# Order of work at the changes of stage in a kernel of LoRA, int4 FFN and residual

## The chip, the core and the metric

One core of a Trainium2 chip runs one program. The metric is the time on the device in microseconds (us); the kernel before takes 1628.03 us (median of 3 runs, 1625.7 to 1629.33).

## The reference

For 8 sequences of 256 tokens, x has 1024 columns:

```
c   = x @ W.T + b + 2 * (x @ A[slot]) @ B[slot]      # rank 16, one slot of 32 per sequence
g,u = c @ dequant(gate).T, c @ dequant(up).T         # 2752 rows, int4 codes, scale and zero per 64
out = x + (silu(g) * u) @ dequant(down).T
```

All in float32. Gate, up and down come as codes with two nibbles per value; the weight is (nibble - zero) * scale.

## The kernel before

**Numbers.** Every float32 operand is split into a high part, rounded by ScalarE to fp32r, and a low part (value less high part), made by VectorE ("low"). A product is three matmuls: high x high, high x low, low x high. So each operand costs one ScalarE copy (`round_*`) and one VectorE subtraction (`low_*`) before TensorE may use it.

**Halves and c.** The 8 sequences are worked in two halves (h) of four; a half is two column groups (n) of 512 tokens. For each n TensorE makes c in eight tiles of 128 rows ("units" u = 0 to 7 for n = 0, 8 to 15 for n = 1): 24 matmuls of 512 columns with a tile of W (`wT`, staged in `raw` and `zz`), and two narrow ones for the adapters (`lora_out`). During units 0 and 8 it also multiplies x by A (`lora_in`). B is loaded into `t2f` as eight copies of its 16 rows, by sixteen requests of 16 rows each (`load_b`, L231).

**Gate and up.** A half's products follow Strassen's scheme as Winograd has it: of a 2 x 2 block product seven are computed instead of eight. Blocks of c are B11, B21 (n = 0) and B22 (n = 1, lower tiles); T1 = c of n = 1, upper tiles, less B11; T2 = lower tiles less T1; T3 = T2 less B11; T4 = B21 less T2. They lie in `T`. Weights come in ten pairs (j) of code tiles (`guq`, zeros and scales `gusz`), from which VectorE makes A11, A12, A21, A22 (`weights`, three operations of 1024 columns each) and four sums S1 to S4 (`sums`, `sum_s4`). Each of the seven is rounded and subtracted into a ring `Wr` of five slots, and TensorE makes two products (g = 0, 1; 12 matmuls each) of it: A11, S1, S2, A12, S3, S4, A22. PSUM banks A, B, C and E hold them; S2 starts from a copy of bank A (`take_seed_b`, ScalarE), S3 from one of bank B (`take_seed_c`), A22 waits for a join of banks C and E on VectorE. Gated results h = silu(g) * u go to DRAM (`hsp`). The rest of the 2752 rows is a last, mixed set of eleven products (X1, P1, P5, X3, P6, X2, P2, P7, X4, P3, P4), at the end of which the next half's (or the down stage's) first operands are prepared.

**Down.** Four passes of 24 steps. A step takes a tile of h (`load_h`, three buffers) and a tile of down weights (made by VectorE from codes `dq` and zeros and scales `dsz`, `down_weights`; these rows are repeated from four source rows by one broadcast request, L257). VectorE adds the residual x (`load_residual`) when a pass ends.

**What sets the order.** Each engine's list is written out by hand, and semaphores say what waits. All transfers are asked for by SP, one after another, in one list: a request whose wait isn't met holds up all behind it. The lists that matter here: SP's at the start of a half (x, W, adapters A and B, then the first two code tiles, then units 6 and up); ScalarE's and VectorE's for n = 1, where VectorE per tile makes T1 or T2 and, in between, the first pair's weights and sums; and the ends of the halves.

L681 is VectorE's subtraction, L409 ScalarE's copy; both are helpers' lines and serve all operands. L1085 to L1087 are the matmuls of c, L1113 to L1115 those of the pairs, L1228 to L1231 those of down.

Of the kernel before, what the change touches and what calls it, by code (L numbers as in the profile page):

```python
# [10 lines left out]
ds = bass.ds  # L11
# [36 lines left out]
A11, S1, S2, A12, S3, S4, A22 = range(OPS)  # L48
LAST = ("X1", "P1", "P5", "X3", "P6", "X2", "P2", "P7", "X4", "P3", "P4")
# [6 lines left out]
HALF_UNITS = 2 * KT  # L56

# [13 lines left out]
def product(h, j, s, g):  # L71

    return h * HALF_PRODUCTS + j * 2 * OPS + s * 2 + g + 1

# [5 lines left out]
def op_no(h, j, i):  # L80

    i = LAST_ORDER.index(i) if j == PAIRS else i
    return h * HALF_OPS + j * OPS + i + 1
# [14 lines left out]
def build(nc, xT, idx, wT, bias, loraA, loraB, guq, gusz, dq, dsz, hsp, out):  # L98
    ctx = ExitStack()
    with ctx:  # L100
# [39 lines left out]
        lh_hi, c_hi, t_hi, o_hi = sem("lh_hi"), sem("c_hi"), sem("t_hi"), sem("o_hi")  # L140
# [9 lines left out]
        summed, t_half, t_made = sem("summed"), sem("t_half"), sem("t_made")  # L150
        joined, hf_done, evicted = sem("joined"), sem("hf_done"), sem("evicted")
# [23 lines left out]
        def x_stage(n, c):  # L175

            return (c, 0, 1) if n == 0 else (4 + c % 2, c // 2, 2)

# [36 lines left out]
        def _(sp):  # L215
# [4 lines left out]
            def load_w(h, u):  # L220
                sp.dma_start(w_raw(u), wT[u % KT, :, :]).then_inc(w_in[w_stage(u)], 16)
# [53 lines left out]
            for h in range(HALVES):  # L275
# [17 lines left out]
                load_x(h, 1, 1)  # L293
                sp.wait_ge(a_lo, h * 2 + 1)
# [11 lines left out]
                for t in range(2):  # L306
                    load_gate_up(t, t)
# [34 lines left out]
                if h == 0:  # L342
                    for c in range(4):
                        load_x(1, 0, c)
                else:
                    for t in range(H_RAW):
                        load_h(t)
                    sp.wait_ge(d_scaled, down_tiles(0))
                    load_down(2)
                for e in range(2):  # L350
                    store_h(h, PAIRS, e)
                if h == 1:
                    sp.wait_ge(d_scaled, down_tiles(1))
                    load_down(3)
                for e in range(2, 4):
                    store_h(h, PAIRS, e)
# [46 lines left out]
        def _(act):  # L403
# [26 lines left out]
            def round_b(h, n):  # L430
                act.wait_ge(b_in, (h * 2 + n + 1) * 16 * 2 * (P // R))
# [13 lines left out]
            def evac(h, n, m):  # L445

                act.wait_ge(c_mm, unit(h, n, m) + 1)
                s = (B11, B21)[m // MB] if n == 0 else B22
                act.activation(t_part(s, 0, (m % MB) * NT, (m % MB + 1) * NT), ps[:, COND_BANKS[m % 4], :],
                               ACT.Identity, bias=bcol[:, m:m + 1]).then_inc(c_hi, 1)  # L450

            def round_t(h, i, s, q0, q1, src):

                act.wait_ge(t_made, h * 12 + i + 1)
                copy(t_part(s, 0, q0, q1), src, t_hi)

            def round_op(h, j, i):

                a, c, d, e, f5 = roles(j)
                if j < PAIRS:  # L460
                    q = j * OPS + i
# [5 lines left out]
                    else:  # L467
                        act.wait_ge(p_mm, product(h, (q - RING) // OPS, (q - RING) % OPS, 1))
# [32 lines left out]
            def take_seed_b(h, j, g, name=None):  # L501

                act.wait_ge(p_mm, last(h, name) if name else product(h, j, 0, g))
                if j > 0:
                    act.wait_ge(joined, h * (PAIRS * 4 + 2) + j * 4)
                else:
                    act.wait_ge(c_lo, (h + 1) * HALF_UNITS)
# [57 lines left out]
            for h in range(HALVES):  # L565
# [12 lines left out]
                for m in range(KT):  # L578
                    if KT + m + 2 < HALF_UNITS:
                        round_unit(h, KT + m + 2)  # L580
                    if m < MB:
                        round_t(h, m, T1, m * NT, (m + 1) * NT, sg[m % 2])
                    else:
                        evac(h, 1, m)
                        k = m - MB
                        round_t(h, m, T2, k * NT, (k + 1) * NT, t2f[:, k * NT:(k + 1) * NT])
                    if m >= 5:
                        round_op(h, 0, m - 5)
                round_op(h, 0, 3)
                round_op(h, 0, 4)  # L590
                act.wait_ge(c_mm, (h + 1) * HALF_UNITS)
                for q in range(2):
                    round_t(h, KT + q, T3, q * D, (q + 1) * D, zz[:, 4 + 2 * q:6 + 2 * q, :].rearrange("p s n -> p (s n)"))
                for j in range(PAIRS):
# [4 lines left out]
                    take_seed_b(h, j, 0)  # L599
                    take_seed_b(h, j, 1)  # L600
                    round_op(h, j, 5)
                    if j == 0:
                        for q in range(2):
                            round_t(h, KT + 2 + q, T4, q * D, (q + 1) * D, t2f[:, q * D:(q + 1) * D])
                    take_e(h, j, 0)
                    take_e(h, j, 1)
                    round_op(h, j, 6)
                    take_seed_c(h, j, 0)
                    take_seed_c(h, j, 1)
                    if j + 1 < PAIRS:  # L610
                        round_op(h, j + 1, 0)
                        gate_psum(h, j, 0, BANK_A[0], 3)
# [23 lines left out]
                else:  # L636
                    round_wd(0)
                take_e(h, PAIRS, 0, "P5")
                if h == 0:
                    act.wait_ge(p_mm, last(0, "X3"))  # L640
                    round_x(1, 0, 0)
                    round_x(1, 0, 1)
                else:
                    round_wd(1)
                    round_h(0)
                take_seed_c(h, PAIRS, 0, "P6")
                if h == 0:
                    round_x(1, 0, 2)
                    round_x(1, 0, 3)
                else:  # L650
                    round_wd(2)
# [10 lines left out]
                gate_mixed(h, 1, "X4")  # L662
                act.wait_ge(joined, (h + 1) * (PAIRS * 4 + 2))
# [15 lines left out]
        def _(dve):  # L679
# [28 lines left out]
            def low_c(h, n, m, done):  # L708

                dve.wait_ge(c_hi, h * 12 + (n * 4 + m) + 1)  # L710
                s = (B11, B21)[m // MB] if n == 0 else B22
                q0, q1 = (m % MB) * NT, (m % MB + 1) * NT
                i = dve.scalar_tensor_tensor(t_part(s, 1, q0, q1), ps[:, COND_BANKS[m % 4], :], bcol[:, m:m + 1],
                                             f(t_part(s, 0, q0, q1)), op0=ALU.add, op1=ALU.subtract)
                if done:
                    i.then_inc(c_lo, 1)

            def t_tile(h, m, dst, minus):

                q0, q1 = (m % MB) * NT, (m % MB + 1) * NT  # L720
                dve.scalar_tensor_tensor(dst, ps[:, COND_BANKS[m % 4], :], bcol[:, m:m + 1], f(t_part(minus, 0, q0, q1)),
                                         op0=ALU.add, op1=ALU.subtract).then_inc(t_half, 1)
                dve.wait_ge(t_half, h * 12 + m + 1)
                dve.tensor_tensor(dst, dst, f(t_part(minus, 1, q0, q1)), ALU.subtract).then_inc(t_made, 1)

            def low_t(h, i, s, q0, q1, src, done):
# [575 lines left out]
```

## Time and profile before

| | |
|---|---|
| median of 3 runs | 1628.03 us |
| profiled execution: time, span | 1624.17 us, 1622.4 us |
| TensorE busy | 1528.7 us (94%) |
| VectorE busy | 1032.5 us (64%) |
| ScalarE busy | 492.7 us (30%) |
| mean granted TensorE clock | 0.974 |

The profile is of one execution; its time (1624.17 us) is a little over its span, which runs from the first to the last instruction. Busy shares are means over stages that have different limits.

### The profile page before, as it was taken

To read this page: it belongs to the slowest core of one execution; us is meant where nothing else is said; L and a number is where in the kernel's file an instruction comes from. 1 tells how busy PE (TensorE), PEld (TensorE's weight loads), DVE (VectorE), ACT (ScalarE), POOL (GpSimd) and SP (SyncE) were. 2 spreads that over 40 slices of the span, in tenths; PEclk is the share of its full clock that TensorE was granted. 3 is DMA by queue.
4 is the path that set the end of the run, shared out by engine and by line. 5 is a ranking of instruction groups with operands and counts; after the bars stand their busy time and mean duration, and the time that the engine had idled before them with its cause. 6 is when DMAs were issued, how large, how long until landed. Compare 5 with 4: busy or idle time off the path is not lost.

```text
span 1622.4 us, 16800 instructions
## 1 busy us (share of the span) xinstructions
PE 1528.7 (94%) x6686; PEld 1258.9 (78%) x6686; DVE 1032.5 (64%) x1138; ACT 492.7 (30%) x638; POOL 1.4 (0%) x6
## 2 busy tenths in 40 slices
PE   8896899999999899969999999997799999999998
PEld 6775688888888677748888888885688788888887
DVE  4388888788777235898787877855567574323222
ACT  4334233333333333233333333332232132221210
POOL 0000000000000000000000000000000000000000
PEclk9998999999999999989999999997899999999999
DMA  6520122222220462202222222132665663622631
GB/s 201 156 72 20 65 71 79 71 66 69 83 70 29 126 195 92 65 26 90 67 66 71 72 65 65 65 92 81 215 192 161 234 192 98 240 90 80 219 97 53
DMA packets 57918, 168.88 MB, mean 104 GB/s; under 512 B 7152, under 2 KB 8176, under 8 KB 56816
## 3 DMA queue, kind: packets, MB, share of 16 engines
q1 hardware_dynamic: 57840, 167.80, 31.7%
q8 instruction: 53, 0.87, 0.2%
q14 instruction: 25, 0.20, 0.0%
HBM read 136.84 MB, written 30.93 MB: 103 GB/s over the span
## 4 chain that ended last, share of the span: by engine, by line
PE 41%; DMA 9%; DVE 3%; SPq 1%; ACT 0%; issue 0%; DVEq 0%; ACTq 0%
PE ps L1113 7%; PE ps L1114 7%; PE ps L1115 7%; PE ps L1228 7%; PE ps L1231 7%; PE ps L1230 6%; DMA buf<-hsp 6%; DMA t2f<-dsz 3%; DVE Wr L681 1%; DVE buf L895 1%; DVE zz L915 0%; ACT Wr L409 0%; DVE buf L897 0%; DVE T L681 0%; DMA outT<-zz 0%
## 5 line engine op out<-in xcount | busy, mean ns | idle before, releaser
L1113 PE MATMUL ps<-T,Wr 128*128 128x512 f32 x1208 | 476.3, 394 | 47.7 <-ACT ps L409 27.0
L1114 PE MATMUL ps<-T,Wr 128*128 128x512 f32 x1208 | 474.9, 393 | 0.0
L1115 PE MATMUL ps<-T,Wr 128*128 128x512 f32 x1208 | 474.2, 393 | 0.0
L681 DVE TENSOR_TENSOR Wr<-buf,Wr 128x1024 fp32r<-128x1024 f32 (+2 forms) x244 | 290.3, 1192 | 256.5 <-ACT Wr L409 256.2
L409 ACT ACTIVATE Wr<-buf 128x1024 fp32r<-128x1024 f32 (+2 forms) x244 | 251.0, 1033 | 566.7 <-PE ps L1115 228.4
L1113 PEld LDWEIGHTS ps<-T,Wr 128*128 128x128 f32 x1208 | 229.9, 190 | 99.0 <-issue 39.0
L1228 PE MATMUL ps<-Wr,T 128*128 128x512 f32 x704 | 277.6, 394 | 19.5 <-DVE Wr L681 9.5
L1231 PE MATMUL ps<-Wr,T 128*128 128x512 f32 x704 | 276.3, 392 | 0.0
L1115 PEld LDWEIGHTS ps<-T,Wr 128*128 128x128 f32 x1208 | 229.8, 190 | 48.1
L1114 PEld LDWEIGHTS ps<-T,Wr 128*128 128x128 f32 x1208 | 229.9, 190 | 47.8
L1230 PE MATMUL ps<-Wr,T 128*128 128x512 f32 x672 | 264.0, 393 | 0.0
L1228 PEld LDWEIGHTS ps<-Wr,T 128*128 128x128 f32 x704 | 133.9, 190 | 50.0 <-DVE Wr L681 15.0
L1231 PEld LDWEIGHTS ps<-Wr,T 128*128 128x128 f32 x704 | 133.8, 190 | 28.3
L1230 PEld LDWEIGHTS ps<-Wr,T 128*128 128x128 f32 x672 | 127.9, 190 | 26.4
L1085 PE MATMUL ps<-T,Wr 128*128 128x512 f32 x256 | 102.7, 401 | 16.2 <-DVE Wr L681 16.2
L751 DVE TENSOR_TENSOR buf<-buf,sz 128x1024 f32<-128x1024 int32 (+1 forms) x88 | 105.7, 1201 | 3.1
L753 DVE TENSOR_TENSOR buf<-buf,sz 128x1024 f32<-128x1024 f32 (+1 forms) x88 | 105.6, 1200 | 3.0
L786 DVE TENSOR_TENSOR buf<-buf 128x1024 f32<-128x1024 f32 (+1 forms) x88 | 101.2, 1173 | 1.6
L1086 PE MATMUL ps<-T,Wr 128*128 128x512 f32 x256 | 101.8, 398 | 0.0
L1087 PE MATMUL ps<-T,Wr 128*128 128x512 f32 x256 | 101.4, 396 | 0.0
L409 ACT ACTIVATE ps<-ps 128x512 f32<-128x512 f32 x86 | 49.7, 581 | 136.3 <-PE ps L1115 136.3
L855 DVE TENSOR_TENSOR zz<-ps,zz 128x512 f32<-128x512 f32 x80 | 53.1, 685 | 40.4 <-PE ps L1115 40.4
(61 smaller groups left out, 853.6 us busy)
## 6 DMA issues: line engine op xcount, KB each, us to landing
buf<-hsp SPq DMA_DIRECT2D x84, 512.0 KB, 7.9
raw<-guq SPq DMA_DIRECT2D x44, 512.0 KB, 3.9
hsp<-zz SPq DMA_DIRECT2D x84, 256.0 KB, 2.4
zz<-wT SPq DMA_DIRECT2D x28, 512.0 KB, 3.7
t2f<-dsz SPq DMA_DIRECT2D x24, 512.0 KB
sz<-gusz SPq DMA_DIRECT2D x44, 256.0 KB, 4.4
zz<-xT SPq DMA_DIRECT2D x8, 1024.0 KB, 6.4
outT<-zz SPq DMA_DIRECT2D x16, 512.0 KB, 3.0
```

The lines of the kernel that those rows point to most:

```text
L409: act.activation(dst, src, ACT.Copy).then_inc(done, 1)
L681: dve.tensor_tensor(dst, src, f(high), ALU.subtract).then_inc(done, 1)
L751: dve.tensor_tensor(shape(dst), shape(q), zeros, ALU.subtract).then_inc(centered, 1)
L753: dve.tensor_tensor(shape(dst), shape(dst), scales, ALU.mult).then_inc(scaled, 1)
L1085: pe.matmul(o, wh, xh, start=(k == 0), stop=False)
L1086: pe.matmul(o, wh, xl, start=False, stop=False)
L1113: pe.matmul(o, wh, th, start=(first and k == 0), stop=False, skip_group_check=True)
L1114: pe.matmul(o, wh, tl, start=False, stop=False, skip_group_check=True)
L1115: i = pe.matmul(o, wl, th, start=False, stop=(k == MB - 1), skip_group_check=True)
L1228: pe.matmul(o, wh, hh, start=(k == 0), stop=False)
L1230: pe.matmul(o, wh, hl, start=False, stop=False)
L1231: i = pe.matmul(o, wl, hh, start=False, stop=(k == KS - 1))
```

## The change

1. **Transfers.** Each load of B is two requests instead of sixteen, each a broadcast of the 16 rows with the eight copies as its leading dimension. The first two code tiles are asked for after the first x of n = 1 rather than after the second B. At the end, scale tiles 2 and 3 are asked for before h(0) to h(2). The first residual goes from before the down loop into steps 8 and 12 of pass 0.
2. **First pair.** Its weights 0 to 2 and its sums are made during n = 0. Its products run in the order A11, S1, A12, S2, S3, S4, A22.
3. **Tiles of c in pairs.** For n = 1 the tiles come as 0, 4, 1, 5, 2, 6, 3, 7. T1 of a tile and T2 of its partner follow each other; T2 is then one operation (from PSUM, bias and T1 as float32) where it was two. T3 and T4 are made piece by piece as soon as their tiles are there.
4. **Seeds and joins.** The first pair's seeds of bank B are taken right after the last tile, before T3 is rounded. Its first gate, its joins and its second T4 piece change places.
5. **Ends of halves.** ScalarE takes the seeds of P6 before it rounds the next half's x, and rounds x later; at the very end four down tiles are made before the first mixed h, and h(0) to h(2) are rounded between later steps.

The core of the diff:

```
+FIRST = (A11, S1, A12, S2, S3, S4, A22)
+TILES = (tuple(range(KT)), tuple(m for k in range(MB) for m in (k, k + MB)))
...
             def load_b(h, n):
                 for b in range(2):
-                    for r in range(0, P, R):
-                        sp.dma_start(t2f[r:r + R, b * D:(b + 1) * D], loraB[ds(adapters[h][n * 2 + b], 1), :, :]
-                                     .rearrange("s p n -> (s p) n")).then_inc(b_in, 16)
+                    sp.dma_start(t2f[:, b * D:(b + 1) * D], loraB[ds(adapters[h][n * 2 + b], 1), :, :]
+                                 .broadcast_to([P // R, R, D])).then_inc(b_in, 16)
...
                 load_x(h, 1, 1)
+                for t in range(2):
+                    sp.wait_ge(u_lo, unit(h, 0, t) + 1)
+                    load_gate_up(t, t)
                 sp.wait_ge(a_lo, h * 2 + 1)
...
                 load_b(h, 1)
-                for t in range(2):
-                    load_gate_up(t, t)
...
                 else:
+                    for i in range(2):
+                        sp.wait_ge(d_scaled, down_tiles(i))
+                        load_down(i + 2)
                     for t in range(H_RAW):
                         load_h(t)
-                    sp.wait_ge(d_scaled, down_tiles(0))
-                    load_down(2)
-                for e in range(2):
-                    store_h(h, PAIRS, e)
-                if h == 1:
-                    sp.wait_ge(d_scaled, down_tiles(1))
-                    load_down(3)
-                for e in range(2, 4):
+                for e in range(4):
                     store_h(h, PAIRS, e)
...
-            for n in range(2):
-                load_residual(0, n)
...
+                    if p == 0 and k in (8, 12):
+                        load_residual(0, k // 12)
@@ ScalarE, n = 1 @@
+                for i in range(KT):
+                    if KT + i + 2 < HALF_UNITS:
+                        round_unit(h, KT + i + 2)
+                    if i == 0:
+                        round_op(h, 0, A11)
+                    if i == KT - 2:
+                        round_op(h, 0, S1)
+                    if i % 2 == 1:
+                        evac(h, 1, i)
+                    if i == KT - 1:
+                        round_op(h, 0, A12)
+                    round_t(h, i)
+                round_op(h, 0, S2)
+                for g in range(2):
+                    take_seed_b(h, 0, g)
                 for q in range(2):
+                    round_late(h, T3, q)
+                round_op(h, 0, S3)
@@ ScalarE, end of a half @@
                 take_e(h, PAIRS, 0, "P5")
-                if h == 0:
-                    act.wait_ge(p_mm, last(0, "X3"))
-                    round_x(1, 0, 0)
-                    round_x(1, 0, 1)
...
                 take_seed_c(h, PAIRS, 0, "P6")
...
                 if h == 0:
+                    round_x(1, 0, 0)
                     round_unit(1, 0)
+                    round_x(1, 0, 1)
+                else:
+                    round_h(0)
+                    round_wd(4)
                     round_h(1)
-                    round_wd(4)
                     round_wd(5)
@@ VectorE, n = 0 @@
+                    if m in (2, 4, 5):
+                        weights(h, 0, (2, 4, 5).index(m))
...
+                    if m == KT - 1:
+                        sums(h, 0)
@@ VectorE, n = 1 @@
+                    if i == 0:
+                        low_op(h, 0, A11)
+                    if i > 0:
+                        low_t(h, i - 1)
+                    if i == 3:
+                        weights(h, 0, 3)
+                    elif i == MB:
+                        make_t3(h, 0)
+                    elif i == MB + 1:
+                        make_t4(h, 0)
+                    elif i == KT - 2:
+                        low_op(h, 0, S1)
+                    elif i == KT - 1:
+                        low_op(h, 0, A12)
+                        sum_s4(h, 0)
+                    if i % 2 == 0:
+                        make_t1(h, i)
                     else:
+                        low_c(h, 1, i, False)
+                        make_t2(h, i)
+                low_t(h, KT - 1)
+                low_op(h, 0, S2)
+                make_t3(h, 1)
                 for q in range(2):
+                    low_late(h, T3, q)
+                low_op(h, 0, S3)
+                make_t4(h, 1)
@@ VectorE, end of h = 1 @@
+                    for w in range(4):
                         low_wd(w)
+                        if w < 3:
+                            down_weights(w + 2)
                 hidden_mixed(h, 0)
...
+                    low_h(0)
+                    down_weights(5)
+                    low_wd(4)
+                join_last(h, BANK_C[0], "P7", tt[0], joined)
+                if h == 1:
+                    down_weights(6)
+                hidden_mixed(h, 1)
+                if h == 1:
+                    low_h(1)
@@ TensorE, pairs @@
+                            elif s == A12 and j == 0:
+                                pe.wait_ge(seed_b, h * (PAIRS * 2 + 2) + g + 1)
```

`make_t2` is one VectorE operation, `t_raw(i) = PSUM + bias - t_raw(i - 1)`; `make_t3` and `make_t4` are two each on 1024 columns.

## Rows read from the trace of the kernel before

**Rows 1.** The page, part 1: busy us, share of the span, instructions.

```profile
PE 1528.7 (94%) x6686; PEld 1258.9 (78%) x6686; DVE 1032.5 (64%) x1138; ACT 492.7 (30%) x638; POOL 1.4 (0%) x6
```

**Rows 2.** Table by stretches: length; busy (count) PE, PEld, DVE, ACT, POOL; clock; DMA.

```profile
54.00:64.00 10.00, 5.01 (x16) 3.87 (x15) 5.15 (x6) 4.95 (x7) 0.00 (x0) 0.83 0.60 189
88.00:186.00 98.00, 77.73 (x327) 62.96 (x327) 89.20 (x95) 32.42 (x42) 0.00 (x0) 0.91 0.18 62
190.00:540.00 350.00, 350.00 (x1546) 289.82 (x1545) 267.61 (x282) 117.35 (x159) 0.00 (x0) 1.00 0.20 67
547.00:559.00 12.00, 5.87 (x18) 4.35 (x17) 5.65 (x6) 7.19 (x9) 0.00 (x0) 0.72 0.52 172
604.00:617.00 13.00, 6.05 (x19) 4.75 (x18) 5.39 (x7) 5.46 (x7) 0.00 (x0) 0.74 0.63 193
641.00:739.00 98.00, 77.85 (x326) 62.98 (x325) 89.09 (x95) 32.41 (x42) 0.00 (x0) 0.91 0.19 61
1108.00:1160.00 52.00, 32.22 (x105) 24.52 (x104) 21.81 (x34) 7.70 (x11) 0.00 (x0) 0.74 0.46 145
```

**Rows 3.** Timeline, TensorE: start, us, what [idle before <- its releaser].

```profile
59.86 0.56 PE L1085 MATMUL ps<-T,Wr 128*128 128x512 f32 x1 [4.99 <-DVE Wr L681]
...
148.54 0.76 PE L1113 MATMUL ps<-T,Wr 128*128 128x512 f32 x1 [10.44 <-ACT ps L409]
...
1113.31 0.76 PE L1113 MATMUL ps<-T,Wr 128*128 128x512 f32 x1 [4.37 <-DVE zz L874]
...
1153.85 0.80 PE L1228 MATMUL ps<-Wr,T 128*128 128x512 f32 x1 [9.27 <-DVE Wr L681]
```

**Rows 4.** Timeline, ScalarE, first copies after two long waits.

```profile
57.40 1.06 ACT L409 ACTIVATE Wr<-zz 128x1024 fp32r<-128x1024 f32 x1 [12.25 <-DMA zz<-wT]
...
551.31 2.24 ACT L409 ACTIVATE T<-buf 128x1024 fp32r<-128x1024 f32 x2 [11.22 <-DMA buf<-xT]
```

**Rows 5.** Timeline, SP: requests for adapters, scale rows and h.

```profile
41.17 7.31 SPq L231 DMA_DIRECT2D t2f<-loraB  x16
...
1079.77 0.64 SPq L257 DMA_DIRECT2D t2f<-dsz  x1
...
1115.15 0.59 SPq L257 DMA_DIRECT2D t2f<-dsz  x1
...
1133.76 0.43 SPq L269 DMA_DIRECT2D buf<-hsp  x1
```

**Rows 6.** Timeline, VectorE, end of the second half.

```profile
1123.27 0.43 DVE L893 TENSOR_SCALAR buf<-raw 128x512 int32<-128x512 int32 x1 [7.93 <-DMA t2f<-dsz]
...
1129.74 0.68 DVE L836 TENSOR_TENSOR zz<-ps,zz 128x512 f32<-128x512 f32 x1
...
1150.78 0.43 DVE L893 TENSOR_SCALAR buf<-raw 128x512 int32<-128x512 int32 x1 [19.76 <-DMA t2f<-dsz]
```

**Rows 7.** Table by stretches, while only scale rows are moved.

```profile
1097.00:1104.00 7.00, 7.00 (x32) 5.81 (x31) 5.92 (x9) 4.42 (x8) 0.00 (x0) 1.00 0.26 105
```

**Rows 8.** Timeline, VectorE, n = 1: starts in a run of operations.

```profile
92.41 0.74 DVE L721 SCALAR_TENSOR_TENSOR zz<-ps,bcol,T 128x512 f32<-128x512 f32 x1
...
93.79 0.69 DVE L747 TENSOR_SCALAR buf<-raw 128x1024 int32<-128x1024 int32 x1
...
96.92 0.68 DVE L681 TENSOR_TENSOR T<-zz,T 128x512 fp32r<-128x512 f32 x1
...
97.52 1.22 DVE L681 TENSOR_TENSOR Wr<-zz,Wr 128x1024 fp32r<-128x1024 f32 x1
...
98.65 0.75 DVE L721 SCALAR_TENSOR_TENSOR zz<-ps,bcol,T 128x512 f32<-128x512 f32 x1
...
113.19 3.61 DVE L786 TENSOR_TENSOR buf<-buf 128x1024 f32<-128x1024 f32 x3
```

**Rows 9.** Timeline, all engines: a tile is rounded, then the next unit.

```profile
89.65 0.63 ACT L409 ACTIVATE T<-zz 128x512 fp32r<-128x512 f32 x1 [4.15 <-DVE zz L724]
...
91.27 1.22 DVE L681 TENSOR_TENSOR Wr<-zz,Wr 128x1024 fp32r<-128x1024 f32 x1 [0.25 <-ACT Wr L409]
```

More of the change, by code:

```diff
@@ L68, in unit, with place, product_at, product @@
     return h * HALF_UNITS + n * KT + m
-def product(h, j, s, g):
+def place(j, i):
+    return FIRST.index(i) if j == 0 else i
+def product_at(h, j, s, g):
     return h * HALF_PRODUCTS + j * 2 * OPS + s * 2 + g + 1
+def product(h, j, i, g):
+    return product_at(h, j, place(j, i), g)
 def last(h, name):
@@ L598, in _ @@
                         round_op(h, j, 4)
-                    take_seed_b(h, j, 0)
-                    take_seed_b(h, j, 1)
+                    if j > 0:
+                        take_seed_b(h, j, 0)
+                        take_seed_b(h, j, 1)
                     round_op(h, j, 5)
                     if j == 0:
-                        for q in range(2):
-                            round_t(h, KT + 2 + q, T4, q * D, (q + 1) * D, t2f[:, q * D:(q + 1) * D])
+                        round_late(h, T4, 0)
                     take_e(h, j, 0)
@@ new lines, in make_t2, with low_t @@
+            def make_t2(h, i):
+                k = i // 2
+                dve.wait_ge(c_mm, unit(h, 1, i) + 1)
+                dve.wait_ge(t_made, h * KT + i)
+                dve.scalar_tensor_tensor(t_raw(i), ps[:, COND_BANKS[i % 4], :], bcol[:, MB + k:MB + k + 1], t_raw(i - 1),
+                                         op0=ALU.add, op1=ALU.subtract).then_inc(t_made, 1)
+            def low_t(h, i):
+                k = i // 2
+                s = (T1, T2)[i % 2]
+                dve.wait_ge(t_hi, h * KT + i + 1)
+                low(t_part(s, 1, k * NT, (k + 1) * NT), t_raw(i), t_part(s, 0, k * NT, (k + 1) * NT), c_lo)
@@ L972, in _ @@
                         last_weights(h, 1)
-                    if j == 0:
-                        t4_piece(h, 0)
-                        t4_piece(h, 1)
                     low_op(h, j, 5)
                     if j == 0:
-                        for q in range(2):
-                            low_t(h, KT + 2 + q, T4, q * D, (q + 1) * D, t2f[:, q * D:(q + 1) * D], late_lo)
+                        low_late(h, T4, 0)
                     if j + 1 < PAIRS:
                         weights(h, j + 1, 1)
+                        if j == 0:
+                            low_late(h, T4, 1)
                         low_op(h, j, 6)
+                        if j == 0:
+                            hidden_psum(h, j, 0, BANK_A[1], 3)
+                            join(h, j, 1)
                         weights(h, j + 1, 2)
@@ L1016, in _ @@
                     low_a(1, 0)
-                    for c in range(4):
-                        low_x(1, 0, c)
                 else:
@@ L1150, in t_ready @@
                     elif s in (T1, T2, B22):
-                        pe.wait_ge(c_lo, unit(h, 1, (KT, MB)[s == T1]))
+                        pe.wait_ge(c_lo, unit(h, 1, (KT, KT - 1)[s == T1]))
                     else:
@@ L1155, in _ @@
                 for j in range(PAIRS):
-                    for s in range(OPS):
-                        q = j * OPS + s
-                        slot = OP_SLOT[q % RING]
+                    for at, s in enumerate(FIRST if j == 0 else range(OPS)):
+                        slot = OP_SLOT[(j * OPS + at) % RING]
                         for g in range(2):
```

220 lines of the change are left out of this document (104 added, 116 removed).

## The prediction

> **What bounds the kernel now.** The page first: TensorE is busy for 94% of the span [rows 1], so a reordering can win only where TensorE waits, and I looked for those places. The table by stretches prices them. In the quiet stretch from 190 to 540 us TensorE starts 1546 matmuls in 350 us, 0.2264 us each, at a granted clock of 1.00 [rows 2]. A stretch that holds n matmuls therefore needs 0.2264 n; what is over is the price of its stall, lower clock included. By that rule [rows 2]: 54 to 64: 10 - 16 x 0.2264 = 6.4 us; 88 to 186: 98 - 327 x 0.2264 = 24.0; 547 to 559: 7.9; 604 to 617: 8.7; 641 to 739: 24.2; 1108 to 1160: 28.2. Together 99.4 us. (Some matmuls are narrower, so 6.4, 8.7 and 24 are a little low.) All lie at changes of stage, and the granted clock there is 0.72 to 0.91.
>
> The TensorE rows and those of its suppliers name the causes. Before S2 of the first pair TensorE waits 10.44 us for a seed copy on ScalarE [rows 3], and in that stretch VectorE is busy for 89.2 of 98 us: VectorE is what is late. At 57.40 ScalarE had waited 12.25 us for a unit of W [rows 4], whose request stands on SP behind sixteen adapter requests that take 7.31 us to issue, until 48.5 [rows 5], and behind four for code tiles. At 551.31 ScalarE had waited 11.22 us for x of the second half [rows 4], and the seed for P7 stands behind that wait. At the end TensorE waits 4.37 us for a join and 9.27 us for h [rows 3], and VectorE 7.93 and 19.76 us for scale rows [rows 6].
>
> **Adapters, and code tiles asked for earlier.** Sixteen requests (7.31 us) become two; a broadcast request takes 0.59 us to issue [rows 5], so 1.2 us. Unit 6 of W, asked for at 48.5 and four requests of some 0.6 us before, so at about 50.9, goes out at about 42.4. What goes ahead of it in the queues? The x chunk and the two adapter transfers. Here a row decides: the scale rows, repeated from four source rows, leave the sixteen engines 0.26 busy at 105 GB/s [rows 7], so four engines carry them, and such a 512 KB transfer is used 8.1 us after its request (1115.15 to 1123.27) [rows 5, 6]. The adapters are repeated eight times; on eight engines two of them load each engine with as much as one scale transfer, so I take 8.1 us: landed by 49.7, unit 6 some 1.3 us later (a quarter of 512 KB / 105 GB/s), then a copy and a subtraction (1.1 + 1.2 us): 53.3, against 54.9 when TensorE wants it (59.86 less its 4.99 us of waiting [rows 3]). If spread over sixteen engines it lands earlier, which gains nothing more; if it is slower by half, the stall is 2 to 3 us. I take 0: gain 6.4 and 8.7. The moved code tiles stand on SP ahead of the second A adapters and unit 4; unit 4 waits there for unit 2's low part anyway. The same cut lets x of the second half go out some 6 us earlier at the change of half, while its rounding moves behind the seed, so nothing between P5 and P7 waits for a transfer: 7.7 of the 7.9 us.
>
> The Trainium skill, page "DMA: Bandwidth & Descriptors", section "Rules for kernel authors", says that a leading zero-stride broadcast of c copies confines a transfer to at most c engines; it speaks against this edit, and the row of the scale transfer agrees (four groups, 0.26 of sixteen engines). By the page the adapters use eight of sixteen engines, by a full spread all; the sum is the same in both cases as long as the cover of unit 6 holds, and its loss is the first rival.
>
> **First weights and sums moved, tiles in pairs.** Weights of 1024 columns cost VectorE 3.13 us (93.79 to 96.92), three sums 3.6, a 512 subtraction 0.60 (96.92 to 97.52), a 1024 one 1.13 (97.52 to 98.65), a T tile of two operations 1.38 (92.41 to 93.79) [rows 8]; a piece of T3 or T4 is two 1024 operations, 2.3. Three weights and the sums, 13.0 us, go to the first pass over x, where each unit of 5.7 us asks VectorE for two 1024 operations and one of 512, some 3 us. They land between the subtractions of units 4 to 10, and by the same prices each unit's own subtraction stays 0.7 to 2 us ahead of TensorE. Cost there 0; if the cover fails, one weights, 3 us.
>
> For the new order I walked VectorE from the first T tile to the low part of A11 of pair 1. Its work: four T1 tiles 5.5; four T2 tiles, now one operation each, 3.0; eight subtractions of T 4.8; four of B22 2.6; five units 5.7; weights of A12 3.1; T3 and T4, four pieces, 9.2; eleven 1024 subtractions (S1, A12, S2, S3, S4, A22, four of T3 and T4, A11 of pair 1) 12.4; S4's sum 1.2; three weights and sums of pair 1, 13.0; one gated product and two joins 1.9. That is 62.4 us. Added to it is the ping-pong: a tile is made, ScalarE rounds it, then the next unit, and only then VectorE goes on: 91.27 less 89.65 = 1.62 us [rows 9], five times, and, estimated, 4.5 us of shorter ones at tiles 5 to 7: 12.6. Sum 75. TensorE's own work over the same stretch is six units of 24 matmuls (5.43) and two narrow ones, 5.7 each, and fourteen products of 12 (2.72): 72.3. So VectorE still ends last, by about 3 us: some 0.7 at the last unit and 2.3 before A11 of pair 1 (its subtraction stands behind weights and sums on VectorE). I charge no clock for waits that short. S1 and A12 pulled ahead of S2 are what covers the seeds: S1's 5.4 us. Both bounds: VectorE 3 us faster, remainder 0; 5 us slower by handovers, remainder 8. I take 3: gain 21.0 and 21.2. The lag is paid back afterwards: VectorE is busy for 267.6 of 350 us in the pairs [rows 2].
>
> **The end.** The scale tiles 2 and 3 now go ahead of h(0) on SP and wait for VectorE's codes. Scale rows 0 asked for at 1079.77 [rows 5]: used at 1087.9 (8.1 us), rows 1 at 1093.0 (5.1 more). A down tile is three half-width operations, about 1.9 us (0.43 for the first against 0.69 at full width [rows 6, 8]). Tiles 0, 1 done 1091.6, rows 2 asked 1092.0, used 1100.2; tiles 2, 3 done 1097.4, rows 3 asked 1097.8, used 1105.9; h(0) behind them on those four engines 1.3 us: 1107.2. Rounding 1.1, subtraction 1.2, tile 5 1.9, a half subtraction 0.7, the join for P4 0.7: 1112.8, much as before (1113.31 [rows 3]). Then tile 6, mixed h, h(1), join, gate, gated, tile-5 subtraction, tile 7, h(2), gated: about 10.3 us, 1123.1 where it was 1130.4 (1129.74 + 0.68 [rows 6]). The store and the first h request took 3.3 us with two residual requests between (1133.76 [rows 5]); now 2.7: 1125.8. Scale rows 4 follow at 1126.7, behind 1.3 us of h: used at 1136.1; tile 8 and h(3) 1.9 + 1.2: TensorE starts step 3 at 1139.3 instead of 1153.85: gain 14.5. If h(0) overtakes the scale rows, the join comes 5 us earlier: 19.5; if scale rows take half as long again: 8. Each residual, 1 MB, now falls into the steps of pass 0, about 2.6 us on all engines each; h is ahead of TensorE by several us there, but the queue is full, so I charge 1 us (0 to 5).
>
> **Sum.** 6.4 + 8.7 + 21.0 + 21.2 + 7.7 + 14.5 - 1 = 78.5 us. The profiled execution took 1624.17 us (span 1622.4): 1545.7. The median of before, 1628.03, stands 3.9 above it: 1549.5, so 1549.
>
> **Rivals.** (1) The adapters stay the bound: on eight engines with x and units beside them they come 3 us later than taken, in both halves, with 2 us of clock each. For it: VectorE and ScalarE waits on broadcast rows [rows 6]. Against: 1.6 us of slack. 1559. (2) The pairs of tiles stay bound by VectorE: remainder 8 instead of 3 in each half, and the seed late enough to lower the clock, 2 us each. For it: VectorE 89.2 of 98 busy; against: 13 us taken out. 1563. (3) The end gains only 6: h(0) behind two scale transfers, a wait of VectorE moved rather than removed. 1558. (4) All slacks hold and h(0) comes early: 1538. (5) Slower than before: the lag at A11 of pair 1 isn't paid back, and each of the 20 changes of pair costs what VectorE's order leaves. At 2.3 us each that is 46 back, 1595; it ends above 1628 from 3.9 us a pair. Against it: 82 us of idle VectorE in 350 [rows 2]. That the moves do nothing has no support: three waits named above are broken by order alone.
>
> **Chances.** Forecast (1541 to 1556) 0.45; rival 1 0.12, 2 0.16, 3 0.13, 4 0.10, 5 0.04. Two sizes together would reach 1572. The range 1533 to 1571 leaves out rival 5 and combinations. Faster than before by over 0.2%, about what a measurement here can tell, 0.95; within it 0.01; slower 0.04.
>
> **What would show it.** No TensorE wait for W at unit 6 in either half; the two adapter requests side by side on SP; TensorE gaps under 3 us between the last unit and A11 of pair 1, none of 10 before S2; none before P7; in the down stage a wait at P4 of about 4 us that stays, none at the last two banks of step 0, and about 4 us at step 3 on scale rows. Wrong if a wait over 5 us stands at A12 or A22 of the first pair, or if pass 0 stalls on h at steps 15 to 18, behind the residuals.

## The result, and the profile after

The changed kernel took **1581.81 us** in the median of 4 runs (1579.27 to 1583.32), the kernel before 1628.41 beside it (now also 4 runs); the ratio is 0.9715, 95% interval 0.9698 to 0.9732. So it is faster by 46.6 us, where 78.5 had been predicted, and its time lies above the predicted range. The profiled execution took 1581.56 us with a span of 1579.8.

First the page, part 1, as [rows 1]: TensorE does the same 6686 matmuls, and its share rises from 94% to 96%.

```profile
PE 1522.3 (96%) x6686; PEld 1254.8 (79%) x6686; DVE 1024.1 (65%) x1130; ACT 490.8 (31%) x638; POOL 1.4 (0%) x6
```

Then the table by stretches of the changed kernel, as [rows 2]: length; busy time (count) of PE, PEld, DVE, ACT, POOL; granted clock; DMA share and GB/s. Here is every stretch that the prediction priced or that newly costs something, and three (16 to 18, 20 to 29, 1054 to 1058) whose rates are wanted below.

```profile
16.00:18.00 2.00, 2.00 (x8) 1.73 (x7) 0.30 (x1) 1.17 (x2) 0.00 (x0) 0.50 1.03 397
20.00:29.00 9.00, 9.00 (x51) 7.68 (x50) 1.43 (x2) 1.06 (x1) 0.00 (x0) 1.00 1.03 179
29.00:43.00 14.00, 8.87 (x32) 6.82 (x31) 8.02 (x8) 8.03 (x12) 0.00 (x0) 0.76 0.80 247
59.00:71.00 12.00, 8.32 (x27) 6.55 (x26) 6.87 (x7) 4.81 (x7) 0.00 (x0) 0.72 0.34 106
88.00:186.00 98.00, 95.38 (x430) 78.66 (x429) 81.78 (x88) 40.53 (x57) 0.00 (x0) 1.00 0.20 65
538.00:551.00 13.00, 9.60 (x37) 7.42 (x36) 8.40 (x10) 8.54 (x10) 0.00 (x0) 0.87 0.30 114
585.00:598.00 13.00, 8.66 (x30) 6.84 (x29) 7.35 (x8) 5.46 (x7) 0.00 (x0) 0.74 0.33 103
641.00:739.00 98.00, 94.53 (x417) 77.40 (x416) 91.30 (x96) 37.95 (x51) 0.00 (x0) 1.00 0.18 60
1054.00:1058.00 4.00, 4.00 (x19) 3.34 (x18) 3.79 (x7) 1.46 (x3) 0.00 (x0) 1.00 0.25 98
1066.00:1119.00 53.00, 37.49 (x147) 29.74 (x146) 27.92 (x40) 12.54 (x17) 0.00 (x0) 0.84 0.46 136
1174.00:1184.00 10.00, 8.05 (x29) 6.16 (x28) 3.96 (x6) 1.58 (x2) 0.00 (x0) 0.83 0.49 157
1211.00:1225.00 14.00, 7.32 (x21) 5.51 (x21) 11.37 (x17) 2.59 (x3) 0.00 (x0) 0.76 0.42 167
```

The end of the first down pass had a price before, too; its stretch in the kernel before:

```profile
1254.00:1268.00 14.00, 10.27 (x40) 8.07 (x39) 10.92 (x16) 2.53 (x3) 0.00 (x0) 0.88 0.42 168
```

By the prediction's rule (length less 0.2264 us for each matmul) the prices compare so:

| stretch | before | after | gain predicted | gain measured |
|---|---|---|---|---|
| first adapters, 29 to 43 | not listed | 6.8 | 0 | -6.8 |
| unit 6 of W, first half | 6.4 | 5.9 | 6.4 | 0.5 |
| first pair, first half | 24.0 | 0.6 | 21.0 | 23.4 |
| change of half | 7.9 | 4.6 | 7.7 | 3.3 |
| unit 6 of W, second half | 8.7 | 6.2 | 8.7 | 2.5 |
| first pair, second half | 24.2 | 3.6 | 21.2 | 20.6 |
| end, up to step 3 | 28.2 | 19.7 | 14.5 | 8.5 |
| inside pass 0 (1174 to 1184) | - | 3.4 | -1 (whole pass) | -3.4 |
| end of pass 0 | 4.9 | 9.2 | | -4.3 |

The measured column sums to 44.3 us; the two profiled executions differ by 42.6. The 34 us that are missing do not lie in the first pair, which gave 44.0 us in its two halves where 42.2 were forecast, but wherever something waits for a transfer.

Line numbers of the changed kernel are others: L714 is VectorE's subtraction, L430 ScalarE's copy, L933 the join, L976 the addition of the residual at a pass's end; L1159 to L1166 are the matmuls of c, L1187 those of the pairs, L1303 those of down. In the experiments they shift by a few lines. The timeline of TensorE shows the waits of these stretches, as [rows 3] (start, length, [idle before <- releaser]). The long one before S2, a seed copy on ScalarE, is gone. At 35.96 and 65.43 TensorE waits for VectorE's part of the adapters and of unit 6; at 170.33 for A11 of pair 1, 2.01 us where the prediction had 2.3; at 545.03 and 1077.49 for the join ahead of P7 and P4; at 1104.73 for step 3; at 1219.47 for the end of the first down pass.

```profile
35.96 1.19 PE L1166 MATMUL ps<-lh,Wr 128*128 128x256 f32 x4 [5.13 <-DVE lh L737]
...
65.43 0.77 PE L1159 MATMUL ps<-T,Wr 128*128 128x512 f32 x1 [3.68 <-DVE Wr L714]
...
170.33 0.50 PE L1187 MATMUL ps<-T,Wr 128*128 128x512 f32 x1 [2.01 <-DVE Wr L714]
...
545.03 0.47 PE L1187 MATMUL ps<-T,Wr 128*128 128x512 f32 x1 [3.40 <-DVE zz L933]
...
1077.49 0.77 PE L1187 MATMUL ps<-T,Wr 128*128 128x512 f32 x1 [9.76 <-DVE zz L933]
...
1104.73 0.79 PE L1303 MATMUL ps<-Wr,T 128*128 128x512 f32 x1 [5.63 <-DVE Wr L714]
...
1219.47 0.76 PE L1303 MATMUL ps<-Wr,T 128*128 128x512 f32 x1 [6.68 <-DVE zz L976]
```

Behind each of these but the one at 170.33 stands a transfer; at 1219.47 it is h, for which ScalarE had waited 6.53 us at 1212.69. ScalarE's timeline, as [rows 4]:

```profile
30.81 1.91 ACT L430 ACTIVATE Wr<-t2f 128x2048 fp32r<-128x2048 f32 x1 [9.58 <-DMA t2f<-loraB]
...
62.97 1.06 ACT L430 ACTIVATE Wr<-zz 128x1024 fp32r<-128x1024 f32 x1 [10.94 <-DMA zz<-wT]
...
539.69 1.06 ACT L430 ACTIVATE T<-buf 128x1024 fp32r<-128x1024 f32 x1 [5.59 <-DMA buf<-xT]
...
1072.04 1.06 ACT L430 ACTIVATE Wr<-buf 128x1024 fp32r<-128x1024 f32 x1 [11.83 <-DMA buf<-hsp]
```

VectorE's one long wait ahead of step 3, as [rows 6], 13.89 us where it was 19.76:

```profile
1101.66 0.43 DVE L954 TENSOR_SCALAR buf<-raw 128x512 int32<-128x512 int32 x1 [13.89 <-DMA t2f<-dsz]
```

And where SP asks for what is late, as [rows 5]:

```profile
14.14 1.55 SPq L255 DMA_DIRECT2D t2f<-loraB  x2
...
48.67 1.40 SPq L255 DMA_DIRECT2D t2f<-loraB  x2
50.12 2.71 SPq L246 DMA_DIRECT2D zz<-wT  x2
...
525.83 2.73 SPq L242 DMA_DIRECT2D buf<-xT  x4
...
1058.63 1.43 SPq L293 DMA_DIRECT2D buf<-hsp  x3
```

From request to use: the first adapters 30.81 - 14.14 = 16.7 us; unit 6, behind the second adapters, 62.97 - 50.12 = 12.9; the first x chunk of the second half, behind adapters asked for at 523.81, 539.69 - 525.83 = 13.9; h(0), behind a scale tile, 1072.04 - 1058.63 = 13.4. Now the rates, in the last column of the table by stretches. While W and x fill the queue ahead of the adapters (16 to 18) it is 397 GB/s. A scale transfer alone, led by four groups (1054 to 1058, as [rows 7]), runs at 98, a quarter of that; with the adapters, led by eight copies, in flight (20 to 29), everything together runs at 179, a little under half.

### The profile page after: what moved, and what is told of

It is laid out like the page before. It is cut to its first block and busy times, and to the rows that moved or that the text cites. A ratio compares the mean times of both kernels' runs of the same rounds, so it can differ in the third digit from the quotient of the medians.

```text
span 1579.8 us, 16702 instructions
## 1 busy us (share of the span) xinstructions
PE 1522.3 (96%) x6686; PEld 1254.8 (79%) x6686; DVE 1024.1 (65%) x1130; ACT 490.8 (31%) x638; POOL 1.4 (0%) x6
## 5 line engine op out<-in xcount | busy, mean ns | idle before, releaser
L1187 PE MATMUL ps<-T,Wr 128*128 128x512 f32 x1208 | 472.2, 391 | 18.8 <-DVE zz L933 13.2
L714 DVE TENSOR_TENSOR Wr<-buf,Wr 128x1024 fp32r<-128x1024 f32 (+2 forms) x244 | 289.9, 1191 | 254.1 <-ACT Wr L430 253.8
L430 ACT ACTIVATE Wr<-buf 128x1024 fp32r<-128x1024 f32 (+2 forms) x244 | 251.0, 1033 | 576.5 <-PE ps L1189 206.2
L1303 PE MATMUL ps<-Wr,T 128*128 128x512 f32 x704 | 276.9, 393 | 14.6 <-DVE Wr L714 7.8
L1187 PEld LDWEIGHTS ps<-T,Wr 128*128 128x128 f32 x1208 | 227.7, 188 | 69.0 <-issue 17.1
L1303 PEld LDWEIGHTS ps<-Wr,T 128*128 128x128 f32 x704 | 133.7, 190 | 44.5 <-DVE Wr L714 16.1
L1159 PE MATMUL ps<-T,Wr 128*128 128x512 f32 x256 | 104.1, 407 | 9.5 <-DVE Wr L714 9.5
L430 ACT ACTIVATE ps<-ps 128x512 f32<-128x512 f32 x86 | 49.7, 581 | 132.7 <-PE ps L1189 132.7
```

What stands on the lines that cost most here:

```text
L430: act.activation(dst, src, ACT.Copy).then_inc(done, 1)
L714: dve.tensor_tensor(dst, src, f(high), ALU.subtract).then_inc(done, 1)
L1159: pe.matmul(o, wh, xh, start=(k == 0), stop=False)
L1187: pe.matmul(o, wh, th, start=(first and k == 0), stop=False, skip_group_check=True)
L1303: pe.matmul(o, wh, hh, start=(k == 0), stop=False)
```

## The experiments

All ratios are against runs of the kernel before on the same chip. Where times of two runs are subtracted, the medians of the kernel before beside them lie between 1626.57 and 1628.41. The first four ask why the adapters are slow, each in the changed kernel.

**Sixteen requests put back.**

```
- one request for each adapter, broadcast_to([P // R, R, D])
+ for r in range(0, P, R): a request of 16 rows into t2f[r:r + R]
```

> The changed kernel with the sixteen adapter requests of before put back, all else as changed. Theory: the broadcast's packets are slow (0.35 to 0.4 us for 4 KB, where others take 0.16) because eight engines read the same source rows at once, and everything behind them in the queues waits. Then the waits at the first adapters (5.13 us) and at unit 6 of both halves (3.68 and 4.33) go to under 1 us, though SP issues 6 us longer, and the time is about 1562 (1581.8 less 6.7, 6, 6 and 1 to 3). Rival: the code tiles asked for earlier fill the queues; then these waits stay and the time is 1582 or, with the longer issue, 1588.

1568.06 us, ratio 0.9639 [0.9621, 0.9657]: 13.8 us below the changed kernel. The wait at the first adapters goes. Waits at unit 6 remain (2.12 and 5.77 us); SP again spends 7.33 us on the second adapters' requests ahead of that unit's.

**Four copies in eight requests.** Only the rows that the product reads are fetched (copies 0, 2, 4, 6), in requests of 16 rows; GpSimd zeroes the rest once.

```
- for r in range(0, P, R):
+ for r in range(0, P, 2 * R):
```

> The changed kernel with four of the eight copies of the adapters (rows 0, 32, 64 and 96 on, the ones that meet nonzero rows of the other operand), by eight requests of 16 rows, the buffer zeroed once at the start. Theory: half the bytes and no reading of one row by many engines at once: the three adapter waits gone, x of the second half 3 us earlier, 1556. Rival (queues filled by the code tiles): 1580 or more.

1557.77 us, ratio 0.9581 [0.9560, 0.9602]. No wait is left at the first adapters or at the change of half, 0 and 0.93 us at unit 6. What remains is the down stage (9.37 at P4, 5.75 at step 3, 5.70 at the pass's end). So the adapters' transfer costs the changed kernel 24.0 us. This edit halves the bytes as well, so it doesn't say yet what makes the transfer slow.

**Eight different slots.** The same two requests with the same leading eight, but the eight groups come from eight different slots, so no row is read twice; the adapters' part of the result is other than the reference's.

```
- loraB[ds(adapters[h][n * 2 + b], 1), :, :].broadcast_to([P // R, R, D])
+ loraB[b:SLOTS:4, :, :]
```

> The changed kernel with its two adapter requests, each with a leading dimension of eight, but the eight blocks of 16 rows come from eight different slots, not from one: as many bytes, packets and engines, no repeated row. The adapters' part of the result is thereby another (fixed slots). Theory (the same rows read by eight engines at once): packets of 0.16 us, adapters usable about 8 us after the request, the three waits gone, about 1557. Rival (eight of sixteen engines carry it all, so their queues are long): as the changed kernel, 1582.

1578.62 us, ratio 0.9713 [0.9691, 0.9736], close to the changed kernel (1581.81), with its waits. My theory, that the copies of one row hinder each other, falls.

**A source row for each of sixteen groups.** The 16 rows lead, each repeated eight times, so rows lie at other partitions (again the adapters' part of the result differs), and bytes and requests are the same.

```
- .broadcast_to([P // R, R, D])
+ .rearrange("s p n -> (s p) n").unsqueeze(1).broadcast_to([R, P // R, D])
```

> The changed kernel with the broadcast turned round: sixteen source rows lead, each repeated eight times behind, so that each engine reads its own row eight times; the adapter copies thereby lie at other partitions and the adapters' part of the result is another. Theory (one row by many engines at once): fast, about 1557. Rival one (eight engines confined): fast too, 1557. Rival two (any repeated reading of few rows is slow, also by one engine): adapter packets stay over 0.3 us and the time is 1575 to 1582.

1557.77 us, ratio 0.9582 [0.9562, 0.9602], as with four copies. The stretch from 20 to 29 us of the kernel with eight slots, then of this one:

```profile
20.00:29.00 9.00, 9.00 (x50) 7.71 (x49) 1.78 (x2) 1.06 (x1) 0.00 (x0) 0.92 1.03 181
```

```profile
20.00:29.00 9.00, 9.00 (x50) 7.75 (x49) 4.27 (x3) 5.00 (x9) 0.00 (x0) 0.95 1.02 330
```

With eight leading, 181 GB/s, repeated rows or not; with sixteen, 330 with every row read eight times. The leading count decides. With it at sixteen the second adapters are asked for at 42.47 and unit 6 at 43.75, and the kernel takes 10.3 us less than with sixteen requests of the same bytes (1568.06). So fewer requests are worth something too, where the leading count doesn't stand against them; what part of the 10.3 is SP's issuing was not tried apart. The trace doesn't name the engine that carried a packet, so that it is eight of sixteen engines is inferred from the rates.

The Trainium skill, page "DMA: Bandwidth & Descriptors", section "Rules for kernel authors", says that an outermost dimension of c under 16 confines a transfer to at most c engines. These runs agree: 98 GB/s with four leading and alone, 179 with eight beside W and x, 330 with sixteen there.

Then the down stage must suffer from the same thing, in both kernels: its scale rows are led by four. The next four start from the kernel with four copies (1557.77).

**Scales by 32.** Four requests of 32 partitions for each scale tile; the semaphore counts 80 where it counted 32.

```
- t2f[:, ...] <- dsz[mh, kp].unsqueeze(1).broadcast_to([4, P // 4, D])
+ for g in range(4):
+     t2f[32 * g:32 * (g + 1), ...] <- dsz[mh, kp, g:g + 1].broadcast_to([32, D])
```

> e2_four_copies (1557.8 us) with one more edit: each down scale transfer, before one request that writes four groups of 32 partitions, is four requests of 32 partitions each. Theory: two of the old requests are in flight together with three of h, and h(0), requested about 1035, lands 13.5 us later because two times 512 KB pass through a quarter of the DMA engines (105 GB/s for one alone in the trace of before). With all engines at some 390 GB/s the 2 MB up to h(0) take about 5.4 us. Then DVE's wait ahead of the join falls from 10.3 us to about 2, PE's wait at P4 from 9.4 to under 2, the wait at the fourth step of the down loop (5.75) goes, and the small waits of the first pass (0.9 and 1.6) too: 1533 to 1542. Rival: the transfers are late because too many bytes are asked for at once, however they are cut: 1552 to 1558, with 4 KB packets as slow as now. Second rival: three more issues on SP for each tile (about 0.4 us each) cost what the faster transfer gives: around 1557.

**1527.8 us** (1527.0 to 1529.55), ratio 0.9393 [0.9374, 0.9412]: 30.0 us less, and below the range that I expected, as the wait of 5.70 us at the end of the first pass goes too. The stretch from before P4 to step 3 and behind, TensorE's only waits in it, and h(0):

```profile
1043.00:1096.00 53.00, 51.42 (x226) 41.92 (x225) 41.44 (x61) 18.44 (x25) 0.00 (x0) 1.00 0.71 215
```

```profile
1054.37 0.50 PE L1307 MATMUL ps<-Wr,T 128*128 128x512 f32 x1 [0.68 <-DVE zz L899]
...
1067.14 0.50 PE L1307 MATMUL ps<-Wr,T 128*128 128x512 f32 x1 [0.90 <-DVE Wr L718]
```

```profile
1034.29 1.37 SPq L295 DMA_DIRECT2D buf<-hsp  x3
```

```profile
1039.16 1.06 ACT L434 ACTIVATE Wr<-buf 128x1024 fp32r<-128x1024 f32 x1 [0.48 <-DMA buf<-hsp]
```

h(0) is used 4.9 us after its request instead of 13.4, at the same place in the queue, with more requests ahead of it. The stretch costs 53 - 226 x 0.2264 = 1.8 us where the changed kernel's cost 19.7.

**Residuals back ahead of the pass** (slow scales).

```
+ for n in range(2): load_residual(0, n)      # ahead of the loop over passes
- if p == 0 and k in (8, 12): load_residual(0, k // 12)
```

> e2_four_copies (1557.8 us) with the first pass's two residual transfers back ahead of the down loop, where they stood before the change. Theory of the record that predicted a gain from the move: 1562 to 1563, since h(3) is asked for later. Theory now: inside the pass the two transfers delay the scale tiles of the down weights, and with them VectorE's part of the evictions; ahead of the loop the waits at 1155 to 1163 (2.5 us) go and the end of the first pass falls from 5.7 to about 3.7 us, and the fourth step loses 0 to 5: 1553 to 1558.

1559.05 us, ratio 0.9583 [0.9564, 0.9602]: between the two theories, and no change that can be told. Step 3 waits 11.87 instead of 5.75, the pass's end 3.04 instead of 5.70:

```profile
1089.68 0.80 PE L1306 MATMUL ps<-Wr,T 128*128 128x512 f32 x1 [11.87 <-DVE Wr L717]
...
1196.47 0.77 PE L1306 MATMUL ps<-Wr,T 128*128 128x512 f32 x1 [3.04 <-DVE zz L979]
```

So the move into the pass gives 6.1 us at step 3, and pays it back later.

**The join ahead of h(0)** on VectorE, second half.

```
+ join_last(h, BANK_C[0], "P7", tt[0], joined)
  low_h(0); down_weights(5); low_wd(4)
- join_last(h, BANK_C[0], "P7", tt[0], joined)
```

> e2_four_copies (1557.8 us) with one edit on VectorE: in the second half the join that P4 waits for stands ahead of the rest of h(0) instead of behind it. Theory: h(0)'s landing is late by itself, so the join's place moves the wait: PE's 9.4 us at P4 go, the first step of the down loop waits for h(0) some 4 to 6 us in their place, and the fourth step's wait (5.75) shrinks by at most the few us by which the last stores go out earlier: 1551 to 1556. Rival: the join's place is the whole cost, and nothing takes its place: 1546 to 1548.

1560.37 us, ratio 0.9593 [0.9568, 0.9619]: not faster; a miss of both ranges. The wait at P4 is gone, and in its place the first step waits for h(0), then the steps' banks for the last gates, and step 3 as before (5.72):

```profile
1050.57 0.50 PE L1308 MATMUL ps<-Wr,T 128*128 128x512 f32 x1 [3.68 <-DVE Wr L717]
...
1055.54 0.80 PE L1308 MATMUL ps<-Wr,T 128*128 128x512 f32 x1 [1.46 <-DVE zz L898]
...
1062.99 0.50 PE L1308 MATMUL ps<-Wr,T 128*128 128x512 f32 x1 [1.96 <-DVE zz L898]
```

**Scales and h(3) asked for earlier.**

```
  store_h(h, PAIRS, 0)
+ load_down(4); load_h(3)
  store_h(h, PAIRS, 1..3)
```

> e2_four_copies (1557.8 us) with one edit on SP: the fifth pair of down scales and codes and h(3) are asked for behind the first of the last four stores instead of behind all four. Theory: the fourth step of the down loop waits (5.75 us, 7.8 with the slower clock behind it) because its scales are asked for at 1067, behind the last store; asked for at about 1060 the wait goes or nearly goes: 1549 to 1553. Rival: the transfer is then still slow and shares the engines with the last stores, which the pass's requests wait for: no change, 1556 to 1559.

1553.37 us, ratio 0.9549 [0.9529, 0.9569]: 4.4 us, at the weak end of the theory. The wait at step 3 goes; 8.36 at P4, 2.64 and 2.11 in the pass and 5.28 at its end stay.

The last six ask what the parts of the change are worth once the scale transfers are quick.

**Weights and sums late.** The kernel with scales by 32, the first pair's three dequantised tiles and sums put back into the second group.

```
- for n = 0: if m in (2, 4, 5): weights(h, 0, ...); at the last m: sums(h, 0)
+ for n = 1: if i < 3: weights(h, 0, i); at i = 3: sums(h, 0) and weights(h, 0, 3)
```

> e5_scales_by_32 (1527.8 us) with the first pair's first three dequantised tiles and its sums put back from the first group of tiles of c into the second (13.1 us of VectorE's work in each half). Theory: in the second group VectorE has at most some 8 us idle under TensorE's work, and behind it it is nearly full (41 of 45 us busy), so what does not fit delays the first pair's products: 3 to 13 us in each half, 1534 to 1554 in all. Rival: VectorE's idle time in the second group takes all of it, and the pairing of the tiles of c was what freed the first pair: 1527 to 1531.

1552.6 us, ratio 0.9550 [0.9532, 0.9569]. Here the sums stood behind the fourth tile, which overwrites their source, so the first pair's products are of other numbers. With the sums ahead of it:

> As e9_weights_late (e5_scales_by_32, 1527.8 us, with the first pair's first three dequantised tiles and sums back in the second group of tiles of c), with the sums ahead of the fourth dequantised tile, whose buffer they read (in e9_weights_late they came behind it, so its products were of other numbers). Theory: VectorE's work is what is late, some 12 us in each half, whatever the order of these two: 1547 to 1556. Rival: the time of e9_weights_late came from that order: 1528 to 1545.

1554.54 us, ratio 0.9557 [0.9541, 0.9573], 26.7 us over the kernel with scales by 32: the move alone is worth some 13 us in each half. The wait of 10.44 us before S2 does not come back. What waits, before any product, are the tiles of c of the second group, whose W VectorE prepares late:

```profile
89.41 0.47 PE L1163 MATMUL ps<-T,Wr 128*128 128x512 f32 x1 [2.66 <-DVE Wr L718]
...
105.32 0.47 PE L1163 MATMUL ps<-T,Wr 128*128 128x512 f32 x1 [2.03 <-DVE Wr L718]
116.89 0.77 PE L1163 MATMUL ps<-T,Wr 128*128 128x512 f32 x1 [5.61 <-DVE Wr L718]
```

**The kernel before with scales by 32**, the same edit as above.

> The kernel before the change with one edit: each down scale transfer is four requests of 32 partitions. Theory: a part of what the kernel before loses at its end (28.6 us over full rate up to the fourth step, 5.4 at the end of the first pass) is the slow scale transfers and goes; the waits at the first pair (25 us in each half), at the adapters and between the halves stay: 1597 to 1612. Then the change is worth more (70 to 84 us against e5_scales_by_32) where no transfer is confined than it was worth as made (46). Rival: the kernel before asks for its scales so late that a faster transfer gives little: 1618 to 1626.

1604.23 us, ratio 0.9862 [0.9845, 0.9878], 22.3 us below the kernel before beside it (1626.57), in the expected range. The first pair costs what it did in [rows 2]; its stretch, where the kernel before has 327 matmuls:

```profile
88.00:186.00 98.00, 77.63 (x329) 62.93 (x328) 89.19 (x95) 32.41 (x42) 0.00 (x0) 0.91 0.18 62
```

**Residuals ahead of the pass, scales by 32.**

> e5_scales_by_32 (1527.8 us) with the first pass's two residual transfers back ahead of the down loop. Theory: 1 MB at some 390 GB/s puts h(3) and the fifth scales 2.7 us later, and the fourth step already waits 0.9: 1528 to 1532. Rival: inside the pass the residuals still cost the pass something, as with slow scales: 1523 to 1527.

1532.78 us, ratio 0.9429 [0.9411, 0.9446], 5 us slower: now the residuals' place inside the pass is a gain, and a little above what I gave it. Step 3 waits 7.27 where it waited 0.90:

```profile
1069.95 0.79 PE L1307 MATMUL ps<-Wr,T 128*128 128x512 f32 x1 [7.27 <-DVE Wr L718]
```

**The changed kernel with scales by 32**, adapters left as changed.

> The changed kernel (1581.8 us) with one edit: each down scale transfer is four requests of 32 partitions; the adapters stay in two requests led by eight copies. Theory: adapters and scales are two separate losses of one kind, 24.0 and 30.0 us, at different places of the kernel, so they add: 1548 to 1555. Rival: one hides part of the other: above 1557.

1551.83 us, ratio 0.9544 [0.9525, 0.9563]: 30.0 us below the changed kernel, as with quick adapters; the two losses add. TensorE's waits in the first pass over x are those of the changed kernel:

```profile
36.07 1.19 PE L1167 MATMUL ps<-lh,Wr 128*128 128x256 f32 x4 [5.66 <-DVE lh L738]
65.64 0.47 PE L1160 MATMUL ps<-T,Wr 128*128 128x512 f32 x1 [2.93 <-DVE Wr L715]
```

**Scales by 32 and the early requests together.**

> e5_scales_by_32 (1527.8 us) with the fifth scales and codes and h(3) asked for behind the first of the last four stores (the edit of e8_early_requests, which was worth 4.4 us there). Theory: with fast scale transfers the fourth step waits 0.9 us, and no more than that is to be had: 1526 to 1528.5. Rival: the place of the requests still costs its 4 us: 1522 to 1525.

1527.25 us, ratio 0.9379 [0.9363, 0.9396]: the same as without. The place of those requests mattered only while the transfer was slow. Both beat the changed kernel by 54 us.

## Why the prediction was wrong

**Adapters: the step that failed.** It reads: "on eight engines two of them load each engine with as much as one scale transfer, so I take 8.1 us". Eight engines fit the rates. Missing was what else goes through them: the scale row of 8.1 us came from a stretch with little else in flight (114 GB/s in all, 1115.15 to 1123.27 of the kernel before), while the adapters share their engines with W and x. The first took 16.7 us, and all transfers fell to 179 GB/s meanwhile. And not only unit 6 comes late: the first adapters themselves are what TensorE waits for (6.8 us), and at the change of half x stands behind them. In the table these four stretches come out 23.3 of the missing 34.2 us short; by experiment the adapters cost 24.0. Rival 1 named the mechanism and priced it at 10 us.

**Unit 6's request.** It went out at 50.12, not at 42.4: the second adapters wait on SP for x's progress, which the start's stall delayed. A stall moved a request that the prediction had held fixed; with sixteen rows leading it went out at 43.75.

**First pair: right**, in place and size: 23.4 and 20.6 against 21.0 and 21.2, the rest at A11 of pair 1 (2.01 against 2.3). The part on VectorE's load was tried: put its 13.0 us back, and 26.7 of the 44.0 us are lost again in two halves. What the order of products, the pairs of tiles and the seeds give, each by itself, was not tried; the wait before S2 stayed away even with VectorE's work put back. Rivals 2 and 5 did not come.

**Change of half: 3.3 of 7.7.** The rounding moved as described, but the prediction took x to be there. On VectorE the join stands behind low parts of x, and x behind the adapters; with four copies no wait is left.

**End: 8.5 of 14.5.** The waits at the last two banks went as said. P4 and step 3 wait 9.76 and 5.63 where about 4 each were expected. h(0) was to land 9.4 us after the request of the scale rows ahead of it (1097.8 to 1107.2); it was used 14.0 us after it (1058.04 to 1072.04). It is the scale transfer's four groups that hold it: with scales by 32 it was used 4.9 us after its own request instead of 13.4, at the same place in the queue. Whether h(1) and h(2), asked for right behind it, slow it as well is not shown. It is the mistake of the adapters again: a transfer timed alone, priced in company. The trace of the kernel before held the price in company. Scale rows asked for at 1079.77, with h behind them, were used at 1090.32, 10.6 us later where the prediction has 8.1, and h(0) 15.7 us after its request:

```profile
1083.16 2.09 SPq L269 DMA_DIRECT2D buf<-hsp  x3
```

```profile
1090.32 0.43 DVE L893 TENSOR_SCALAR buf<-raw 128x512 int32<-128x512 int32 x1 [7.19 <-DMA t2f<-dsz]
```

```profile
1098.82 1.06 ACT L409 ACTIVATE Wr<-buf 128x1024 fp32r<-128x1024 f32 x1 [4.15 <-DMA buf<-hsp]
```

Rival 3 had this mechanism, and its gain of 6 is nearer than mine.

**Residuals: -7.7 instead of -1** (3.4 and 4.3). The place alone is not to blame: with slow scales both places give the same time, with quick ones the new place is 5 us better. It is the residuals on top of slow scales; and as the move also gives the 6.1 us at step 3, it comes to about nothing with slow scales.

**Sum.** The kernel before and the changed one, both with scales by 32 and the latter with four copies of the adapters, differ by 1604.23 - 1527.8 = 76.4 us; 78.5 were predicted. So most of the 34 us that are missing go back to confined transfers: quick adapters give the changed kernel 24.0 us and quick scales 30.0, of which the kernel before gains 22.3 as well, which leaves 31.7. The agreement is partly luck: the four copies are no part of the change, the first pair gave 1.8 us more than forecast, and the end gains by other waits than those I walked.

## What to carry to other kernels

Before saving requests by a broadcast, look at which dimension leads it: a transfer led by four or eight groups ran at a quarter or half of the rate, and held up whatever was asked for behind it. The count of requests comes second: four of 32 partitions instead of one took 30 us off this kernel, while two led by sixteen rows took 10.3 us less than sixteen. And time a transfer from a row in which the same neighbours are in flight. Where few groups lead a transfer, repair that first, since orders tried on top of it (join first, residuals ahead, early requests) came out at nothing or little.

## What the runs showed of the hardware

The DMA share in the table by stretches is no sign of free or full bandwidth: it read 1.03 at 397 GB/s and 1.03 at 179. The rate beside it tells. With the adapters in flight the rate falls even where all engines may carry them: from 21 to 24 us the whole core ran at 261 GB/s with sixteen rows leading and at 253 with four copies in eight requests, against 397 ahead of the adapters in the changed kernel; the cause was not tried. And with quick scales the residuals ahead of h(3) cost 6.4 us of waiting at step 3 (0.90 to 7.27): two times 1 MB at 397 GB/s are an estimated 5.3, so the 2.7 of the expectation had counted one of the two.
